# Four buffers in place of two for the rounded tiles and their rests in the routing stage

## The diff under test

The rounded tiles and the rests get four buffers each (RING is 4) in place of two, and each buffer number has a semaphore of its own for its stores. A rounded tile of group t now waits for the stores of group t - 4. The PSUM banks, the whole copies, the scaled tiles and the order of the instructions on every engine stay.

```diff
-        high, low = ([scratch(f"ln2_{n}{i}", [128, PAIRS * T], F32R) for i in range(2)] for n in ("high", "low"))
+        high, low = ([scratch(f"ln2_{n}{i}", [128, PAIRS * T], F32R) for i in range(RING)] for n in ("high", "low"))
-        stored = [sem(f"ln2_stored{i}") for i in range(2)]
+        stored = [sem(f"ln2_stored{i}") for i in range(RING)]
                 def copy_turned(t):
-                    q = t % 2
+                    q, r = t % 2, t % RING
                     act.wait_ge(turned, t + 1)
-                    if t >= 2:
-                        act.wait_ge(stored[q], 64 * (t // 2))
-                    nc.scalar.activation(high[q][:, :], ps_turn[q][:, 0:PAIRS * T], ACT.Copy).then_inc(copied, 1)
+                    if t >= RING:
+                        act.wait_ge(stored[r], 64 * (t // RING))
+                    nc.scalar.activation(high[r][:, :], ps_turn[q][:, 0:PAIRS * T], ACT.Copy).then_inc(copied, 1)
                 def copy_rest(t):
-                    q = t % 2
+                    q, r = t % 2, t % RING
                     act.wait_ge(deducted, t + 1)
-                    nc.scalar.activation(low[q][:, :], ps_turn[q][:, 0:PAIRS * T], ACT.Copy).then_inc(rested, 1)
+                    nc.scalar.activation(low[r][:, :], ps_turn[q][:, 0:PAIRS * T], ACT.Copy).then_inc(rested, 1)
                     for s in range(2):
                         sp.dma_start(to[:, :, s, :].bitcast(F32),
-                                     part[t % 2][s * D:(s + 1) * D, :].bitcast(F32).rearrange("p (m t) -> p m t", t=T)
-                                     ).then_inc(stored[t % 2], 16)
+                                     part[t % RING][s * D:(s + 1) * D, :].bitcast(F32).rearrange("p (m t) -> p m t", t=T)
+                                     ).then_inc(stored[t % RING], 16)
                 for s in stored:
-                    sp.wait_ge(s, 64 * NRG // 2)
+                    sp.wait_ge(s, 64 * (NRG // RING))
                 def deduct(t):
-                    nc.tensor.matmul(ps_turn[t % 2][:, 0:PAIRS * T], minus[:, :], high[t % 2][:, :], start=False,
+                    nc.tensor.matmul(ps_turn[t % 2][:, 0:PAIRS * T], minus[:, :], high[t % RING][:, :], start=False,
```

## The program it belongs to

```python
h = h + _L0_ffn_ref(_layernorm(h, axis=-1), router_w, w1, b1, w2, b2)

def _layernorm(x, axis=-1, eps=1e-05):
    m = jnp.mean(x, axis=axis, keepdims=True)
    v = jnp.var(x, axis=axis, keepdims=True)
    return (x - m) / jnp.sqrt(v + eps)

def _moe(tokens, router_w, w1, b1, w2, b2):
    logits = tokens @ router_w.T                    # 8 experts
    probs = jax.nn.softmax(logits, axis=-1)
    rw, re = jax.lax.top_k(probs, 2)
    rw = rw / jnp.maximum(rw.sum(-1, keepdims=True), 1e-12)
    combine = jnp.zeros((N, E)).at[jnp.arange(N)[:, None], re].set(rw)
    out = tokens
    for e in range(E):
        h = jax.nn.gelu(tokens @ w1[e] + b1[e], approximate=False)
        out = out + combine[:, e:e + 1] * (h @ w2[e] + b2[e])
```

## Where the time went without the edit

| | before |
|---|---|
| time, median of 3 runs | 874.47 us (874.22 to 876.54) |
| profiled execution, time / span | 871.14 us / 869.3 us |
| busy in the span | PE 90%, VectorE 67%, ScalarE 54%, GpSimd 25% |
| routing, 92 to 164 us: clock granted to TensorE | 0.50 to 0.51 of full speed |
| the same, 164 to 173 us | 0.69 |
| rounded copies, first and last start | 93.4 and 160.9 us |
| first matmul of the experts on `xs` | 173.24 us |

### One profiled run, no edit

The page is one execution under the profiler, slowest core; times in us unless marked ns, Lnnn a source line. Parts: engine busy times, 40 slices in busy tenths (PEclk is TensorE's granted clock), DMA queues, the critical chain, the costliest instruction groups (busy, mean ns, idle before and its releaser), DMA issues. The chain is left out here.

```text
span 869.3 us, 19958 instructions
## 1 busy us (share of the span) xinstructions
PE 782.9 (90%) x5634; PEld 576.2 (66%) x5634; DVE 580.9 (67%) x1454; ACT 468.8 (54%) x1096; POOL 220.9 (25%) x342
## 2 busy tenths in 40 slices
PE   6989545699999992999999999999979999999996
PEld 3769445578888881445454454454438999999996
DVE  1886677288888882355555555555555888888886
ACT  4871444266666661555555655555545555565553
POOL 3451744102222223411111111111121223232232
PEclk9999655599999996899999999999997999999999
DMA  9910233301211124222122222222110111111111
GB/s 178 204 20 2 56 91 88 87 21 42 47 46 46 45 49 95 64 60 78 54 68 68 54 72 64 54 72 63 46 32 11 31 34 27 36 27 36 27 27 36
DMA packets 109183, 49.14 MB, mean 57 GB/s; under 512 B 92855, under 2 KB 108299, under 8 KB 109148
## 3 DMA queue, kind: packets, MB, share of 16 engines
q1 hardware_dynamic: 108548, 48.61, 24.1%
q10 hardware_dynamic: 312, 0.08, 0.1%
q0 software_dynamic: 288, 0.02, 0.0%
HBM read 29.01 MB, written 13.37 MB: 49 GB/s over the span
## 5 line engine op out<-in xcount | busy, mean ns | idle before, releaser
L1372 ACT ACTIVATE attn<-at_scores 96x768 f32<-96x768 f32 x128 | 96.4, 802 | 38.1 <-PE at_scores L1296 38.1
L104 POOL TENSOR_TENSOR ln_variance<-ln_power,norm_consts 96x4 f32<-96x4 f32 x64 | 16.1, 252 | 370.8 <-DVE ln_power L98 370.8
L1410 DVE COPY xm<-at_xm 128x384 f32<-128x384 f32 x64 | 35.7, 557 | 105.9 <-PE at_xm L1282 105.9
L1296 PE MATMUL at_scores<-xm,x_scored 64*96 64x384 f32 x512 | 99.6, 508 | 3.4 <-issue 2.7
L1303 PE MATMUL at_ax<-attn,x_tokens 96*64 96x384 f32 x512 | 95.3, 493 | 0.0
L1414 DVE COPY attn_x<-at_ax 128x384 f32<-128x384 f32 x128 | 70.7, 555 | 34.6 <-PE at_ax L1303 31.2
L1130 DVE TENSOR_TENSOR gated<-hidden,ex_gate 128x384 f32<-128x384 f32 x128 | 68.8, 550 | 26.9 <-ACT hidden L1093 15.1
L1611 PE MATMUL la_y<-down_low,hidden_high 128*128 128x256 f32 (+1 forms) x384 | 83.2, 298 | 0.0
L1611 PE MATMUL la_y<-down_high,hidden_high 128*128 128x256 f32 (+1 forms) x384 | 78.3, 286 | 0.4 <-DVE chosen_output L1752 0.4
L1611 PE MATMUL la_y<-down_high,hidden_low 128*128 128x256 f32 (+1 forms) x384 | 77.9, 285 | 0.0
L1093 ACT ACTIVATE hidden<-ex_up,up_bias 128x384 f32<-128x384 f32 x128 | 69.1, 578 | 6.3 <-PE ex_up L1007 4.4
(11 more groups left out here) (187 smaller groups left out, 1731.0 us busy)
## 6 DMA issues: line engine op xcount, KB each, us to landing
x_projected<-xt_dram SPq DMA_DIRECT2D x64, 96.0 KB, 2.4
x_scored<-xt_dram SPq DMA_DIRECT2D x64, 96.0 KB, 2.4
image<-in_x SPq DMA_DIRECT2D x8, 441.0 KB
xs<-ln_high SPq DMA_DIRECT2D x32, 96.0 KB, 2.3
xs<-ln_low SPq DMA_DIRECT2D x32, 96.0 KB, 2.3
xn_dram<-ln_out SPq DMA_DIRECT2D x32, 96.0 KB, 1.7
xt_dram<-ln_turned SPq DMA_DIRECT2D x64, 48.0 KB, 2.0
x_tokens<-xn_dram SPq DMA_DIRECT2D x32, 96.0 KB, 2.1
```

The source lines that it names most:

```text
L1296: last = nc.tensor.matmul(ps_s[b % 2][0:T, bank(s)], x[q][side(s), b * T:(b + 1) * T], mv, start=True, stop=True)
L1372: nc.scalar.activation(attn[b][:, :].rearrange("p (s n) -> p s n", s=2), ps_s[b % 2][0:T, :].rearrange("p (s n) -> p s n", s=2)[:, :, 0:CH ...
L1410: nc.vector.tensor_copy(m[q][:, k * GT:(k + 1) * GT], ps_m[:, bank(0)]).then_inc(even_copied, 1)
```

## On the chip

The edit saved 1.2% of the run time.

With four buffers the kernel took 862.87 us (median of 4 runs, 862.32 to 865.47) against 874.35 us for the kernel before in the same comparison: a ratio of 0.9877, 95% interval 0.9848 to 0.9906. Run again later, beside one of the experiments, the two kernels stood at 863.78 us (6 runs) and 871.98 us (11 runs), a ratio of 0.9912 (0.9897 to 0.9928). The first comparison gives a gain of 11.5 us, the later and more precise one 8.2 us. The profiled executions, 871.14 and 862.32 us, differ by 8.8 us.

A forecast was written before the change was run, and what follows sets the result against it. In routing, ScalarE's rounded copies waited for stores, with VectorE the next limit. Savings of 6 + 2.5 = 8.5 us took 874.5 to 866.0 us, put at 867 for a possible new wait; range 862.5 to 871.5 us.

The forecast's parts named there:

- the 26.2 us: Routing stage: idle time of ScalarE's rounded copies waiting for stores of a rest two groups back; four buffers remove this wait.
- VectorE's 10.4 us of idle time behind a late ScalarE: Routing: VectorE's waits for squares and gates, 3.7 + 14.3 us, less 7.6 us after its last group; part stays.
- the 6 us: Routing: the part of VectorE's 10.4 us idle time counted as saved; the gates copy still needs its group's matmuls.
- 2.5 us at the end of the stage: Routing's end: last rounded copy starts 3.9 us after VectorE is done; about 0.95 us where nothing is late.
- The sum: Routing: 6 us behind VectorE plus 2.5 us at the end, 8.5 us saved, no term added.
- let the stores behind that copy move forward with it: Routing's end: stores and gates behind the last rounded copy move forward with it; the work, bytes and later stages stay.
- a new wait between the engines: Allowance for which the likeliest case was put a little higher, at 867 us in place of 866.0.
- The way to a slower kernel: Experts stage: TensorE's full clock comes later; 25 us at half speed costs 12.5 us, about 878.5 us; slower: chance 0.04.
- two more periods to land: Routing: with four buffers a tile's stores get two more periods to land, which removes the copies' 26.2 us wait.

## Review

### Why the prediction was right

The main cause: the rounded copy waited for the stores of a rest that it does not overwrite. Since that rest is copied one group late, the wait made a loop of one group a turn, 4.31 us long, out of two buffers. With the change the 26.2 us of waits in ten of the 16 copies are gone, and the first experts matmul comes 8.8 us earlier (173.24 to 164.42). With four buffers and the old wait put back the kernel took 1.0005 of the time before (0.9988 to 1.0021), with 26.2 us of waits again. With two buffers, and separate semaphores for the stores of the rounded tiles and of the rests, it took 0.9911 (0.9879 to 0.9942), with no wait for a store.

- The prediction held that the 26.2 us would not all come out, because VectorE is the next limit. That was right: VectorE's last scaled tile ends 6.6 us earlier (157.04 to 150.43). Of VectorE's 10.4 us of idle time behind a late ScalarE the prediction counted 6 us; 6.4 us went, and 4.0 us stay, all before the gates' rests, where VectorE waits for the matmuls and the copy of the gates. That a part stays was reasoned, but no row gave the 6 us: it was chosen, and that it came so close is in part luck.
- The prediction counted 2.5 us at the end of the stage, since the last rounded copy stood 3.9 us behind VectorE's last scaled tile where about 1 us is needed. It now follows after 1.14 us, so 2.8 us went. The 3.9 us held a store that landed about 0.8 us late; with the wait put back on four buffers the copy stood 3.1 us behind, so the change is worth about 2.0 us there. With the wait taken from the last two groups alone the kernel's time fell by 1.9 us (a ratio of 0.9978, 0.996 to 0.9995).
- The sum was 8.5 us; the traces give 6.6 + 2.8 = 9.4 us at the last rounded copy, of which 8.8 us reach the first experts matmul. The prediction let the stores behind that copy move forward with it, without a loss. But the stores of the last groups now stand closer on the sync queue: from the last rounded copy to the start of the last store pass 4.25 us (before 3.90), and from there to the matmul 8.60 us (before 8.40). A later comparison measured 8.2 us (863.78 against 871.98 us, a ratio of 0.9912, 0.9897 to 0.9928).
- The sizes: 862.87 us lies 4.1 us below the 867 us forecast and only 0.4 us inside the range of 862.5 to 871.5. One microsecond of the miss is what was added for a new wait between the engines; the engines got none of that size. Most of the rest is scatter of few runs. The gain of 11.5 us in the first comparison (862.87 against 874.35 us) came down to 8.2 us in the later one, where the kernel before stood 2.4 us lower and the changed kernel 0.9 us higher. In the traces the time behind the first experts matmul, 696.1 us, is the same.
- The way to a slower kernel, TensorE getting its full clock later in the experts stage, did not happen. TensorE was granted half speed through routing in both traces (0.50 between 93 and 155 us after the change), and a clock of 1.00 over the 156.8 us that follow the cut at the first experts matmul. From that matmul to ScalarE's last copy of the stage pass 162.4 us before and 162.2 us after.
- The prediction did not ask what in the wait was too strict. It said that four buffers give the stores two more periods to land. They do, but the stores don't need them: with separate semaphores a rounded copy waits for the stores of its own tile alone, and with two buffers none of them was late, though the tightest had 3.1 us where about 3.0 are needed.

The landing time that made the loop long is 2.2 to 3.1 us, with a median of 2.3, for the 96 KB stores of the kernel before. The Trainium skill (DMA: Bandwidth & Descriptors, the section "Anatomy of one DMA — SWDGE (gpsimd) path") gives a fixed cost of about 2.0 us and a rate of 436 GB/s for GpSimd's transfers; an estimate from that page is 2.0 + 98,304 / 436,000 = 2.2 us. By that rule the trace agrees to 0.1 us with its median of 2.3, though these stores go by the sync queue.

### What to carry to other kernels

Where a copy waits for a store, ask which store frees the buffer that it overwrites, and count that one in a semaphore of its own; a shared count makes the copy wait for the latest store of the set. Then walk the loop in program order: if the next tile that will be waited for is produced behind the waiting copy, two buffers run as one. In this kernel the period was then issue and landing, the copies, and the start of the next store (3.03 + 1.26 + 0.02 = 4.31 us) rather than an engine's own pace. Of the wait that is taken away, expect no more than the next engine's idle time behind it and the end of the stage: here 6.4 of VectorE's 10.4 us and 2.0 to 2.8 us at the end, and not the sum of the waits, 26.2 us. A length that is read once at the end of a stage can hold a late landing; here 0.8 of 3.9 us did.

### What the runs showed of the hardware

The issue of one store on the sync queue, 0.60 to 0.62 us as a rule, now and then took 1.2 to 1.7 us. In the kernel before the longest took 1.31 us, in the one with two buffers and separate semaphores 1.66 us, and with four buffers 0.69 us in the first profile and 1.64 us in the second. That last one fell into mid-stage and cost nothing: the last rounded copy came 63.4 us after VectorE's first sum of the stage in both profiles. At the end of the stage, where the queue sets when the experts start, a slow pair of stores showed in full (0.94 us with buffers of their own for the last two groups alone). In four profiles (two with separate semaphores, one with the old wait put back, one with buffers for the last two groups alone) the slow pair was the rest's stores of the last group but one, 1.99 to 2.35 us where 1.25 to 1.28 is usual; in neither profile of the changed kernel was it. What holds it up was not tested.

```profile
L786 SPq DMA_DIRECT2D xs<-ln_high x32: 596/622/1307, 93.9 to 164.2; - x32
```

```profile
L789 SPq DMA_DIRECT2D xs<-ln_high x32: 604/619/1661, 93.7 to 156.0; - x32
```

These are lines of the rounded tiles' stores in the kernel before and in the one with separate semaphores: the shortest, median and longest issue in ns, and the first and last start in us.
